# A fused vision tower on eight cores: images in three parts, weights in another order, new turns of the two streams

**Profiler page.** The page is one execution under the profiler, slowest core; times in us unless marked ns, Lnnn a source line. Parts: engine busy times, 40 slices in busy tenths (PEclk is TensorE's granted clock), DMA queues, the critical chain, the costliest instruction groups (busy, mean ns, idle before and its releaser), DMA issues.

```text
span 679.0 us, 7625 instructions; the slowest of 8 cores (667.0 to 679.0 us)
## 1 busy us (share of the span) xinstructions
PE 577.8 (85%) x2966; PEld 303.0 (45%) x2966; DVE 342.4 (50%) x732; ACT 328.2 (48%) x684; POOL 85.2 (13%) x68
## 2 busy tenths in 40 slices
PE   3738998798778999998788989989888999995967
PEld 1424444444344445564353445434442554552723
DVE  2597257912444334365586368247334334236764
ACT  0435676566644321232465677866754332006543
POOL 0078000700010003113000000000000002150000
PEclk9887999979978999999886999999995999998879
DMA  8900000200030000000000000000000000000000
GB/s 246 330 13 1 0 1 29 96 1 2 0 143 0 1 0 1 1 0 2 12 1 0 13 1 1 1 0 1 1 1 1 0 1 1 0 1 0 1 0 24
DMA packets 2483, 15.75 MB, mean 23 GB/s; under 512 B 272, under 2 KB 784, under 8 KB 1296
## 3 DMA queue, kind: packets, MB, share of 16 engines
q1 hardware_dynamic: 2448, 15.28, 6.7%
HBM read 14.47 MB, written 0.81 MB: 23 GB/s over the span
## 4 chain that ended last, share of the span: by engine, by line
PE 61%; DVE 20%; ACT 14%; DMA 3%; issue 2%; SPq 0%; DVEq 0%
PE ps L1088 20%; PE ps L1335 10%; PE ps L1386 8%; DVE nm L794 4%; DVE regA L802 3%; PE ps L1205 3%; DMA img<-patches 3%; PE ps L1207 2%; PE ps L1094 2%; PE ps L1138 2%; ACT rs L498 2%; PE ps L1246 2%; ACT lnv L494 1%; PE ps L1227 1%; PE ps L1119 1%
## 5 line engine op out<-in xcount | busy, mean ns | idle before, releaser
L1088 PE MATMUL ps<-z,W 128*128 128x394 f32 (+2 forms) x224 | 88.6, 527 | 5.5 <-DVE z L778 3.3
L1335 PE MATMUL ps<-regA,W1s 128*128 128x396 f16 x384 | 78.5, 341 | 1.9 <-DVE regA L956 1.9
L1386 PE MATMUL ps<-regC,W2s 128*128 128x396 f16 x384 | 69.5, 330 | 0.0
L794 DVE TENSOR_REDUCE nm<-ps 128x2 f16<-128x394 f32 (+1 forms) x128 | 65.3, 556 | 8.0 <-PE ps L1119 8.0
L1088 PEld LDWEIGHTS ps<-z,W 128*128 128x128 f32 (+1 forms) x224 | 39.9, 192 | 38.2 <-DVE z L778 6.1
L1205 PE MATMUL ps<-regA,k 128*69 128x394 f16 (+1 forms) x128 | 46.8, 365 | 11.9 <-DVE nm L794 7.6
L464 POOL TENSOR_TENSOR X<-X,regA 128x396 f32<-128x396 f32 x32 | 32.8, 1029 | 174.2 <-DVE regA L964 173.3
L1119 PE MATMUL ps<-k,regA 128*128 128x197 f16 (+1 forms) x256 | 37.8, 256 | 18.7 <-DVE nm L794 12.6
L1335 PEld LDWEIGHTS ps<-regA,W1s 128*128 128x128 f16 x384 | 34.8, 99 | 37.0 <-issue 11.1
L1386 PEld LDWEIGHTS ps<-regC,W2s 128*128 128x128 f16 x384 | 36.3, 97 | 28.6 <-issue 2.6
L1088 PE MATMUL ps<-sq,C 128*128 128x394 f32 (+1 forms) x80 | 38.1, 559 | 11.0 <-ACT sq L508 5.3
(11 more groups left out here) (209 smaller groups left out, 950.3 us busy)
## 6 DMA issues: line engine op xcount, KB each, us to landing
img<-patches SPq DMA_DIRECT2D x4, 1176.0 KB, 8.6
img<-experts SPq DMA_DIRECT2D x4, 1024.0 KB, 7.8
W<-weights SPq DMA_DIRECT2D x1, 2862.5 KB, 24.9
W<-weights SPq DMA_DIRECT2D x1, 984.0 KB, 14.6
out<-regB SPq DMA_DIRECT2D x4, 198.0 KB, 2.1
C<-consts SPq DMA_DIRECT2D x1, 662.0 KB, 26.7
W<-weights SPq DMA_DIRECT2D x1, 495.0 KB, 5.9
C<-consts SPq DMA_DIRECT2D x1, 325.0 KB, 12.0
```

Of the source, the lines that this page charges most:

```text
L794: V.tensor_reduce(nm[x][0:m, i, cc, 2 * hp:2 * hp + 2], bank(x, b, 2 * T, rows=m).rearrange("p (a t) -> p a t", a=2), AX.X, ALU.max, negat ...
L1088: return mm(bank(x, b, n, rows=rows), lhsT, rhs, start=True, stop=True)
L1335: last = mm(bank(x, j), W1s[:, ws, o:o + P], xe[x][:, e, zp], start=False, stop=(e == NE - 1 and ws == 1))
L1386: last = mm(bank(x, e % 4), W2s[:, ws, o:o + D], hs[x][:, j, hp], start=(j == 0 and ws == 0 and hp == 0), stop=(j == NJ - 1 and ws == 1))
```

**Timings so far.**

| What | Before |
|---|---|
| Time, median of 2 runs | 683.22 us (679.41 to 687.02) |
| Profiled execution: its time, its span (slowest core) | 680.99 us, 679.0 us |
| Spans of the 8 cores | 667.0 to 679.0 us |
| Granted TensorE clock of that core, mean | 0.930 |
| PE busy | 577.8 us (85%) |
| DVE, ACT, POOL busy | 342.4 (50%), 328.2 (48%), 85.2 us (13%) |
| DMA queue of the loads | 15.28 MB, 6.7% of 16 engines' span |
| Granted clock, 40 to 48 us, 48 to 56 us | 0.79, 0.50 |
| DVE L802, one instruction at 128.84 us | 4.61 us |

**Computes.**

```
y = conv(images, conv_w, stride=16)            # 3*16*16 = 768 inputs a patch, 128 outputs
x = concat([cls, y + conv_b]) + pos_emb        # 197 tokens an image
for l in 0, 1:
    h = rmsnorm(x, ln1_l)
    q, k, v = h @ qkv_l.T                      # 8 heads of 16
    x = x + softmax(q k^T / 4) v @ wo_l.T
    h2 = rmsnorm(x, ln2_l)
    x = x + (silu(h2 @ gate_l.T) * (h2 @ up_l.T)) @ down_l.T
h = concat([cls_tok, rmsnorm(x, ln_f)])        # 198 tokens
h = h + memory(layernorm(h))                   # cumulative key-value memory
h = h + experts(layernorm(h))                  # relu(h W1[e] + b1[e]) W2[e] + b2[e], top 1 of 8
h = h + pair_attention(layernorm(h))
h = h + low_rank_experts(layernorm(h))
```

**Modification.** Each image is loaded in three parts of two 128-row slices, each with its own semaphore, and the embedding waits for a part only ahead of its first matmul. The weights `qkv0` get a load and a scaling of their own; that load is ahead of the second stream's image, and the load of the other weights of block 0 is behind it. VectorE scales `gate0` and `up0` after stream 0's attention of block 0, and the output projection waits for it. `ORDER` has new counts for all four engines. In the diff its lists are cut to GpSimd's.

```diff
@@ -51,14 +51,15 @@
          ("ln2_0", 1), ("ln2_1", 1), ("k_b1", 1), ("q_b1", 1), ("k_b2", 1), ("q_b2", 1),
          ("ln_g", 1), ("ln_b", 1), ("o_b", 1), ("tb", 2), ("cb", 2), ("aw", 3), ("ab", 1),
          ("frb", 1), ("ffb", 1)]
-BLOCK0 = [("qkv0", 5 * D), ("wo0", 2 * D), ("gate0", DFF), ("up0", DFF), ("down0", 3 * D)]
+QKV0 = [("qkv0", 5 * D)]
+BLOCK0 = [("wo0", 2 * D), ("gate0", DFF), ("up0", DFF), ("down0", 3 * D)]
 REST = [("qkv1", 5 * D), ("wo1", 2 * D), ("gate1", DFF), ("up1", DFF), ("down1", 3 * D),
         ("k_w1", D), ("q_w1", D), ("k_w2", KD), ("q_w2", KD), ("v_w", D), ("o_w", D), ("v_b", D),
         ("Wr", NE),
         ("tW", 2 * D), ("cW", 2 * D), ("frW", 2 * D), ("ffW", 2 * D),
         ("gt", E2 + 1), ("fc1", E2 * D), ("lA", E2 * BLK), ("lB", E2 * BLK), ("fc2", E2 * D),
         ("br", NTK * NE), ("b1", HID), ("b2", D)]
-WSPEC = FIRST + BLOCK0 + REST
+WSPEC = FIRST + QKV0 + BLOCK0 + REST
 
 
 CFIRST = [("ident", P), ("centre", D), ("mean", D), ("ones", D), ("hmask", 4), ("smask", 4), ("lowrows", 2), ("sel", P)]
@@ -76,12 +77,14 @@
 
 WAT, WTOT = offsets(WSPEC)
 CAT, CTOT = offsets(CSPEC)
-WFIRST, WBLOCK0 = offsets(FIRST)[1], offsets(FIRST + BLOCK0)[1]
+WFIRST, WQKV0, WBLOCK0 = (offsets(spec)[1] for spec in (FIRST, FIRST + QKV0, FIRST + QKV0 + BLOCK0))
 CEARLY = offsets(CFIRST)[1]
 PIECE = NE * HID // 2
 assert NE * HID == NE * NJ * D and PIECE <= KP * IMGS * NPATCH
 
 BLOCKS = 2
+PARTS = 3
+KPP = KP // PARTS
 STEPS = [(i, 2 * g + a) for g in range(2) for i in range(IMGS) for a in range(2)]
 GS = len(STEPS) // 2
 NMAX = 2 * len(STEPS)
@@ -92,37 +95,41 @@
 ORDER = {
     "tensor": [
...
     "gpsimd": [
-        1, 2, 3, 3, 9, 8, 2, 1, 2, 3, 1, 1, 4, 1, 1, 2, 1, 5, 2],
+        1, 1, 1, 1, 2, 2, 1, 1, 8, 8, 1, 1, 2, 1, 1, 1, 1, 2, 1, 1, 2, 4, 2, 1, 2, 1, 1, 1],
 }


@@ -286,13 +293,14 @@
 
 
         first_loaded, block0_loaded, rest_loaded = once("first_loaded"), once("block0_loaded"), once("rest_loaded")
+        qkv0_loaded, qkv0_ready = once("qkv0_loaded"), once("qkv0_ready")
         early_loaded, late_loaded = once("early_consts_loaded"), once("late_consts_loaded")
         expert_loaded = [once(f"expert_piece_loaded{x}") for x in range(STREAMS)]
 
         filled, pos_ready, block0_ready = once("filled"), once("pos_ready"), once("block0_ready")
         pool_step, split_high, split_ready = once("pool_step"), once("experts_high"), once("experts_split")
         fold_mm, fold_ready = once("fold_mm"), once("fold_ready")
-        img_loaded, stored = Signal("img_loaded", by=16), Signal("stored", by=16)
+        img_loaded, stored = [Signal(f"img_part{k}_loaded", by=16) for k in range(PARTS)], Signal("stored", by=16)
 
 
         embed_mm, norm_mm = Signal("embed_mm"), Signal("norm_mm", "rms0 rms1 rms2 rms3 rms4 "
@@ -351,14 +359,17 @@
                 sp.dma_start(dst[:, a:b], src[:, a:b]).then_inc(loaded, 16)
 
             def load(it, x):
-                sp.dma_start(img[x][:, :, :], patches[it, x]).then_inc(img_loaded.of[x], 16)
+                for k in range(PARTS):
+                    ks = slice(KPP * k, KPP * (k + 1))
+                    sp.dma_start(img[x][:, ks, :], patches[it, x, :, ks, :]).then_inc(img_loaded[k].of[x], 16)
 
 
             part(W, weights, 0, WFIRST, first_loaded)
             load(0, 0)
             part(C, consts, 0, CEARLY, early_loaded)
-            part(W, weights, WFIRST, WBLOCK0, block0_loaded)
+            part(W, weights, WFIRST, WQKV0, qkv0_loaded)
             load(0, 1)
+            part(W, weights, WQKV0, WBLOCK0, block0_loaded)
             part(W, weights, WBLOCK0, WTOT, rest_loaded)
             part(C, consts, CEARLY, CTOT, late_loaded)
@@ -739,11 +750,15 @@
             V.tensor_scalar(w("pos", 0, 1), w("pos", 0, 1), w("cls_token"), None, ALU.add).then_inc(pos_ready, 1)
             dve.wait_ge(pos_ready, 1)
 
+            def prepare_qkv0():
+
+                dve.wait_ge(qkv0_loaded, 16)
+                V.tensor_scalar(w("qkv0", 0, 2 * D), w("qkv0", 0, 2 * D), w("ln1_0"), DH ** -0.5, ALU.mult, ALU.mult)
+                V.tensor_scalar(w("qkv0", 2 * D), w("qkv0", 2 * D), w("ln1_0"), None, ALU.mult).then_inc(qkv0_ready, 1)
+
             def prepare_block0():
 
                 dve.wait_ge(block0_loaded, 16)
-                V.tensor_scalar(w("qkv0", 0, 2 * D), w("qkv0", 0, 2 * D), w("ln1_0"), DH ** -0.5, ALU.mult, ALU.mult)
-                V.tensor_scalar(w("qkv0", 2 * D), w("qkv0", 2 * D), w("ln1_0"), None, ALU.mult)
                 V.tensor_scalar(w("gate0"), w("gate0"), w("ln2_0"), None, ALU.mult)
                 V.tensor_scalar(w("up0"), w("up0"), w("ln2_0"), None, ALU.mult).then_inc(block0_ready, 1)
@@ -815,7 +830,7 @@
                     V.tensor_copy(X[x][:, :, 2:L], img[x][:, 0].rearrange("p (i t) -> p i t", i=IMGS)).then_inc(img_used.of[x], 1)
                     V.tensor_copy(X[x][:, :, 1:2], w("pos", 0, 1).unsqueeze(1).broadcast_to([P, IMGS, 1])).then_inc(x_ready.of[x], 1)
                     if it == 0 and x == 0:
-                        prepare_block0()
+                        prepare_qkv0()
                     for l in range(BLOCKS):
                         yield
                         scale_h(2 * l)
@@ -850,6 +865,8 @@
 
                                 dve.wait_ge(stored.of[x], stored.value(it - 1))
                             V.tensor_tensor(on[x][:, g], oS[x][:, g], rs[x][:, g, 0:IT], ALU.mult).then_inc(on_ready.of[x], 1)
+                        if it == 0 and x == 0 and l == 0:
+                            prepare_block0()
                         yield
                         wait(wo_mm, l)
                         add_x(2)
@@ -1089,8 +1106,10 @@
 
                     def embed(it):
 
-                        pe.wait_ge(img_loaded.of[x], img_loaded.value(it))
                         for k in range(KP):
+                            if k % KPP == 0:
+                                loaded = img_loaded[k // KPP]
+                                pe.wait_ge(loaded.of[x], loaded.value(it))
                             last = mm(bank(x, 3, IMGS * NPATCH), w("conv", D * k, D * k + D), img[x][:, k],
                                       start=(k == 0), stop=(k == KP - 1))
                         last.then_inc(embed_mm.of[x], 1)
@@ -1149,7 +1168,7 @@
                         if it == 0:
 
                             if l == 0:
-                                pe.wait_ge(block0_ready, 1)
+                                pe.wait_ge(qkv0_ready, 1)
                             else:
                                 pe.wait_ge(pool_step, PREPARED)
                         wait(normed, 2 * l)
@@ -1223,6 +1242,8 @@
                             product(g, c("sel"), oS[x][:, g], n=IT).then_inc(sum_mm.of[x], 1)
                         for g in range(2):
                             yield
+                            if it == 0 and l == 0:
+                                pe.wait_ge(block0_ready, 1)
                             wait(on_ready, 2 * l + g)
                             last = mm(bank(x, 2, IT), w(f"wo{l}", D * g, D * g + D), on[x][:, g], start=(g == 0), stop=(g == 1))
                         last.then_inc(wo_mm.of[x], 1)
```

More of the change, by code:

```diff
@@ L94 @@
     "tensor": [
[12 rows of a table removed]
-    "scalar": [
[9 rows of a table removed]
-    "vector": [
[6 rows of a table removed]
[15 rows of a table added]
+    "vector": [
[7 rows of a table added]
+    "scalar": [
[9 rows of a table added]
     "gpsimd": [
-        1, 2, 3, 3, 9, 8, 2, 1, 2, 3, 1, 1, 4, 1, 1, 2, 1, 5, 2],
+        1, 1, 1, 1, 2, 2, 1, 1, 8, 8, 1, 1, 2, 1, 1, 1, 1, 2, 1, 1, 2, 4, 2, 1, 2, 1, 1, 1],
 }
```

**Forecast.** PE was taken as 85% busy, with little else to win or lose. From 683.2 us: 4 off for earlier projections, 8 off for splits, 1 added for scaling, 3 off for other turns, giving 669 us; range 655 to 682 us.

**Effect.** Run time went up by 2.6%.

| | Before | After |
|---|---|---|
| Median of all executions | 687.36 us (10 runs) | 707.45 us (12 runs) |
| Ratio, 95% interval | | 1.026 (1.018 to 1.034) |
| Profiled execution: slowest core's span | 679.0 us | 697.8 us |
| Span, median of the 8 cores | 672.0 us | 695.2 us |
| Span less PE's busy time, median of the 8 cores | 100.6 us | 117.1 us |

The ratio leaves out executions in which some cores showed a lower granted clock than the others; the medians hold them. The forecast was 669 us; the kernel became slower.

A forecast was written before the change was run, and what follows sets the result against it.

The forecast's parts named there:

- The projections come 4 us earlier: Start on PE: image in parts and fewer weights ahead of the second image bring both streams' projections forward by about 4 us.
- The expert splits, put behind the preparation of the other weights, save 8 us: GpSimd's splits after the preparation: PE's 10.7 us standstill goes, 3 us of VectorE hanging come back, 8 us saved.
- the strongest way to no gain: Splits meet stream 1's masked multiplication in full, 11 us of hanging only move, new turns add 2 us of waits: 682 us.
- The moved scaling of gate0 and up0 costs 0.8 us: VectorE's moved gate0/up0 scaling costs 0.8 us ahead of the output projection, entered as +1 us in the sum.
- The rest of the new turns gain 3 us: All other reordered turns: counted as a gain of 3 us, PE being 85% busy with little else to lose or win.

**Why the prediction was wrong.**

I had forecast a gain of 2% (669 us) and the kernel became 2.6% slower (ratio 1.026, 1.018 to 1.034).

**The main cause is the new interleaving of the two streams' turns, above all in the second half of the program: it leaves TensorE without work for longer.** With the kernel before and nothing changed but the turns, the time was 1.041 times (1.032 to 1.050) that of the kernel before; with the new loads and nothing of the new turns it was 0.995 times (0.993 to 0.997). With the new loads, old turns in the first half and new ones only from stream 1's pair attention of the first round on, it was 1.028 times (1.024 to 1.032). TensorE's idle time was 100.6 us before, 97.4 us with the loads alone, 112.0 us with the second half's turns added and 117.1 us after the whole change (medians of the eight cores; idle time is the span less TensorE's busy time).

The idle time grew by 16.5 us. From the runs: 3.2 us fewer by the loads (100.6 - 97.4); 4.4 us more by longer holds of VectorE behind GpSimd's expert splits (they cost 18.2 us after and 13.8 us before, by kernels whose splits were cut into pieces); the remaining 15.3 us are other waits that the turns bring. They lie in the second half: between the points where both orders have done the same matmuls, idle time rose from 23.7 to 34.0 us from stream 1's pair attention up to the second round's experts, and from 22.3 to 26.9 us behind that, 14.9 us in all. On top of it TensorE's busy time rose by 6.2 us (571.5 to 577.7), with the mean granted clock of the cores down from 0.940 to 0.929. The turns bring this too (570.6 us with the loads alone, 578.6 us with the second half's turns added), but what of it follows from the idle time was not tried, nor which engine's list brings the waits. The sizes do not add up exactly: the turns alone, at 1.041, cost more time than the whole change less the loads' gain would (about 1.031), though by idle time they cost less, 14.1 us.

Step by step:

- **The projections come 4 us earlier, by the image in parts and the smaller load ahead of the second image.** About right: over the eight cores (medians) they started at 21.9 us for 25.2 us, and at 20.3 us with the loads alone. On the slowest cores it was 23.73 us for 26.09 us: the first wait for the image ended 2.45 us earlier, but the embedding took 7.03 us for 5.71 us, both inside what the cores of the kernel before showed (5.6 to 7.2 us). The load taken from ahead of the second image is 664 KB (984 KB of block 0's weights less the 320 KB of `qkv0`), not 657 KB. The loads by themselves are worth 0.5%, some 3.5 us of 679.
- **The expert splits, put behind the preparation of the other weights, save 8 us of VectorE's waiting behind GpSimd.** Wrong: with the splits in pieces, so that the holds were all but gone, idle time was 13.8 us less before and 18.2 us less after, so the change made the holds cost more. The preparation did come first, and the first split moved to 51.2 us. But I placed the masked multiplications by the old timeline, moved forward as a whole, while the same change also reorders VectorE: its next group of four began at 52.5 us and took 9.92 us. On five cores of eight it began so, 1.3 us behind the split's start. On the other three it began 1.2 us ahead of the split, took 1.20 us, and they ended at 682 to 685 us, the five at 695 to 698 us. Since the slowest core counts, a hold that some cores escape is not saved. The prediction had named this as the strongest way to no gain, at 682 us, but with only 2 us of waits elsewhere.
- **The second split**, in the middle of the first round's second block, I left out of the sum, though a masked multiplication there had already taken 4.61 us. After the change the group began ahead of both of its GpSimd instructions and took 11.61 us for 5.30 us.
- **The moved scaling of gate0 and up0 costs 0.8 us ahead of the output projection.** Two instructions of 0.40 us each; in the changed kernel with the splits in pieces TensorE waited 0.3 us for them.
- **The rest of the new turns gain 3 us, since TensorE is 85% busy and has little to win or lose.** This is the step that failed most. With 101 us of idle time in 679 us there was much to lose. From stream 1's pair attention up to the second round's experts, with no split near, the same matmuls took 198.8 us for 187.0 us (medians of the cores). At one output projection the other stream's matmuls had lain between the last softmax sum and the projection and hidden its normalization; the new turns put them behind it, and TensorE waited 2.36 us for the normalization where it had waited 0.85 us for the scores. Over the second half, the slowest core's TensorE had 18 waits of 1 us or more where it had had 8. I had not compared the new lists with the old ones at all but booked their effect as a small gain.

The mechanism of the holds was right. With each split cut in eight instructions of 256 columns, the group of four masked multiplications that had taken 11.21 us took 1.37 us, and the kernel before took 659.8 us, 0.973 times its time (0.968 to 0.978). The Trainium skill ("SBUF — State Buffer", section "SBUF: two separate sides") says that VectorE and GpSimd contend for a shared pair of ports, when VectorE's instruction runs in a two-port mode or, beside a GpSimd instruction that reads SBUF, has two inputs in SBUF; one of them then holds the pair for a whole instruction while the other is blocked. The trace agrees with the blocking: one multiplication of 0.3 us took up to 5.42 us, the length of one GpSimd instruction of a split. In which mode the multiplications run, no run here shows.

**What to carry to other kernels.**

Where two streams share in-order engines, the interleaving is a parameter by itself: test it apart from the data movement, because a gain of 0.5% in the loads hid under a loss of 4% in the turns. Judge a new order by the idle time of the busiest engine, stage by stage and on all cores, and ask at each serial chain, such as a softmax sum and the multiplication that normalizes by it, whether the other stream still has matmuls between its ends. Before you move a long GpSimd instruction away from VectorE's work, cut it into short ones: here that gained 2.7% without any change in order.

**What the runs showed of the hardware.**

- How long VectorE waited behind GpSimd went by the length of GpSimd's single instructions: four multiplications of 0.3 us beside two GpSimd instructions of 5.4 us took 11.2 us together, beside sixteen of some 0.8 us only 1.4 us. The pieces cost GpSimd 2.4 us (13.3 us for 10.9 us).
- Cores that run the same program reach the same point at different times: the same group of multiplications began at 47.4 to 53.0 us. On three of eight cores it began 1.2 us ahead of GpSimd's split and took 1.20 us, on five 1.3 us behind the split's start and took 9.90 to 9.98 us, a hold of 8.7 us.
